# Row sums of two attentions: inversion in compact form by way of DRAM, and partial sums added in PSUM

### What does this kernel compute?

```python
s = jnp.einsum('bhid,bhjd->bhij', q, k) * SCALE      # 2048 queries, 1597 keys, 16 heads of 64
p = jax.nn.softmax(s, axis=-1)
o = jnp.einsum('bhij,bhjd->bhid', p, v)
...
scores = jnp.einsum('bnhd,bmhd->bhnm', q, k) * scale # 2048 queries, 1601 keys, 16 heads of 16
attn = jax.nn.softmax(scores, axis=-1)
out = jnp.einsum('bhnm,bmhd->bnhd', attn, v).reshape(B, N, IMAGE_DIM)
```

### What does the change do?

The sums of a block are written as rows to DRAM and read back with 4 queries on each of 128 partitions, VectorE inverts that small tile, the result is written to DRAM, read back spread over the partitions, and GpSimd multiplies. In the second attention the transposes and the spreading products go. In the first the two halves of the sums are added in PSUM by two pairs of ones products. The first looks wait for the loads of one head only, and in the first network the order of some steps is changed. The diff, cut to its core:

```diff
-    TAIL_AT = {8: "spread"} if own_sum else {4: "sums", 12: "spread"}
-    INVERT_AT = 3
+    TAIL_AT = {8: "spread"} if own_sum else {}
+    INVERT_AT = 20 if own_sum else 10
+    APPLY_AFTER = 4
...
+        recip, compact, inverse = sb("recip", [P, BLK]), sb("compact", [P, hp, TPB]), sb("inverse", [P, hp, TPB])
 
         if own_sum:
-            sums, recip = [sb(f"sums{a}", [P, 2, BLK]) for a in range(ADDERS)], sb("recip", [P, BLK])
+            sums, spread_sums = [sb(f"sums{a}", [P, 2, BLK]) for a in range(ADDERS)], sb("spread_sums", [P, BLK])
         else:
-            outs, by_query = sb("outs", [P, BLK]), sb("by_query", [P, TPB, hp])
+            outs = sb("outs", [P, BLK])
...
+        def apply(pool, n):
+
+            pool.wait_ge(recip_in, n * (16 * hp) + 16 * hp)
+            pool.wait_ge(out_copied, n + 2)
+            cols = bass.ds(n * BLK, BLK)
+            nc.gpsimd.tensor_tensor(attn[:, cols], attn[:, cols] if own_sum else outs[:], recip[:], ALU.mult).then_inc(attn_done, 1)
...
                 with pool.Fori(0, N) as n:
-                    pool.wait_ge(spread_copied, n + 2)
-                    nc.gpsimd.tensor_tensor(attn[:, bass.ds(n * BLK, BLK)], outs[:], spread_sums[:], ALU.mult).then_inc(attn_done, 1)
+                    apply(pool, n)
             if own_sum:
 
                 for a in range(ADDERS):
@@ -830,29 +839,72 @@
                 pool.wait_ge(prepared, 4)
 
                 pool.sem_inc(sums_added[0], ADDS[0])
-                with pool.Fori(0, N) as n:
+                pool.sem_inc(attn_done, 2)
+                for k in range(ADDS[0]):
+                    add_chunk(pool, nc.gpsimd, 0, k, 0)
+                with pool.Fori(0, N - 1) as n:
                     for k in range(ADDS[0]):
-                        add_chunk(pool, nc.gpsimd, 0, k, n)
+                        add_chunk(pool, nc.gpsimd, 0, k, n + 1)
+                        if k == APPLY_AFTER:
+                            apply(pool, n)
+                apply(pool, N - 1)
...
-            start(sp, first_looks[0::2], looks_in)
+            for j in range(2):
+                start(sp, first_looks[j][0::2], looks_in[j])
...
+            def fetch_sums(n):
+
+                if own_sum:
+                    sp.wait_ge(spread_copied, n + 2)
+                else:
+                    sp.wait_ge(out_copied, n + 2)
+                sp.dma_start(rows[0], (spread_sums if own_sum else outs)[0:P:width, :]).then_inc(sums_out, 16)
+                sp.wait_ge(sums_out, n * 16 + 48)
+                sp.dma_start(compact[:], rows[0].rearrange("j (p k) -> p j k", k=TPB)).then_inc(compact_in, 16)
+
+            def spread_inverse(n):
+
+                sp.wait_ge(inverted, n + 1)
+                sp.dma_start(rows[1].rearrange("j (p k) -> p j k", k=TPB), inverse[:]).then_inc(inverse_out, 16)
+                sp.wait_ge(inverse_out, n * 16 + 16)
+                sp.wait_ge(attn_done, n + 2)
+                for j in range(hp):
+                    sp.dma_start(recip[width * j:width * (j + 1), :], rows[1, j].partition_broadcast(width)).then_inc(recip_in, 16)
+
+            sp.sem_inc(sums_out, 32)
+            FETCH_AFTER, SPREAD_AFTER = (1, 4) if own_sum else (0, 2)
+            PER_BLOCK = -(-loads // (BLOCKS - 1))
+            for b in range(1, BLOCKS):
+                fetch_sums(b - 1)
+                spread_inverse(b - 1)
             with sp.Fori(0, groups // 2 - 1) as i:
                 for par in range(2):
-
-                    for d, copy in enumerate(group_copies(i * 2 + 2 + par, par)):
-                        sp.wait_ge(values_done, i * (2 * BLOCKS * KCH) + (BLOCKS * (par + 1) + 1) * KCH + PACED * d)
-                        start(sp, [copy], stacked[par])
+                    nexts = list(enumerate(group_copies(i * 2 + 2 + par, par)))
+                    for b in range(BLOCKS):
+                        n = i * (2 * BLOCKS) + BLOCKS * (par + 1) + b
+                        for k in range(PER_BLOCK):
+                            for d, copy in nexts[PER_BLOCK * b + k:PER_BLOCK * b + k + 1]:
+                                sp.wait_ge(values_done, i * (2 * BLOCKS * KCH) + (BLOCKS * (par + 1) + 1) * KCH + PACED * d)
+                                start(sp, [copy], stacked[par])
+                            if k == FETCH_AFTER:
+                                fetch_sums(n - 1)
+                            if k == SPREAD_AFTER:
+                                spread_inverse(n - 1)
 
             sp.wait_ge(values_done, (BLOCKS * (groups - 1) + 1) * KCH)
             sp.sem_inc(stacked[0], 16 * loads)
+            for b in range(BLOCKS * (groups - 1), BLOCKS * groups + 1):
+                fetch_sums(b - 1)
+                spread_inverse(b - 1)
...
-            def turn_sums(bank, n):
-
-                pe.wait_ge(out_copied, n + 1)
-                for q in range(TPB):
-                    ins = nc.tensor.transpose(ps[:, bank, q * P:(q + 1) * P], outs[:, q * P:(q + 1) * P], mem.ident[:])
-                ins.then_inc(sums_turned, 1)
-
             def spread(bank, n):
 
-                if own_sum:
-                    pe.wait_ge(sums_joined, n + 1)
+                for a in range(ADDERS):
+                    pe.wait_ge(sums_added[a], n * ADDS[a] + ADDS[a])
                     for j in range(2):
-                        ins = nc.tensor.matmul(ps[DH0 * j:DH0 * (j + 1), bank, :], mem.ones[:, 0:DH0], sums[1][:, j, :],
-                                               start=True, stop=True)
-                else:
-                    pe.wait_ge(recip_done, n + 1)
-                    for q in range(TPB):
-                        for j in range(hp):
-                            ins = nc.tensor.matmul(ps[width * j:width * (j + 1), bank, q * P:(q + 1) * P],
-                                                   by_query[:, q, j:j + 1].to_broadcast([P, width]), mem.ident[:],
-                                                   start=True, stop=True)
+                        ins = nc.tensor.matmul(ps[DH0 * j:DH0 * (j + 1), bank, :], mem.ones[:, 0:DH0], sums[a][:, j, :],
+                                               start=(a == 0), stop=(a == ADDERS - 1))
                 ins.then_inc(spread_ready, 1)
...
+                if kind == "look" and i in (0, PER_HEAD):
+                    pe.wait_ge(looks_in[i // PER_HEAD], 16 * len(first_looks[i // PER_HEAD]))
...
-                dve.wait_ge(sums_turned, n + 1)
-                src = ps[:, bank_of("sums", 0), :].rearrange("p (q j r) -> p q j r", q=TPB, j=hp)[:, :, :, 0]
-                nc.vector.reciprocal(by_query[:], src).then_inc(recip_done, 1)
-
-            def normalise(n):
-                dve.wait_ge(spread_copied, n + 2)
-                nc.vector.reciprocal(recip[:], spread_sums[:]).then_inc(recip_done, 1)
-                dve.wait_ge(recip_done, n + 3)
-                dve.wait_ge(out_copied, n + 2)
-                cols = bass.ds(n * BLK, BLK)
-                nc.vector.tensor_tensor(attn[:, cols], attn[:, cols], recip[:], ALU.mult).then_inc(attn_done, 1)
+                dve.wait_ge(compact_in, n * 16 + 16)
+                nc.vector.reciprocal(inverse[:], compact[:]).then_inc(inverted, 1)
 
             def whole_block(n, last=None):
                 adds = 0
                 for k in range(UNITS):
                     reduce_look(k, n + 1)
-                    if not own_sum and k == INVERT_AT:
-                        invert(n)
-
+                    if last is not None and k == INVERT_AT:
+                        invert(last)
                     if own_sum and adds < ADDS[1] and k >= UNITS * (1 + ADDERS * (adds + 1) + 1) // (NS - 1):
                         add_chunk(dve, nc.vector, 1, adds, n)
                         adds += 1
-                if last is not None:
-                    normalise(last)
                 if not own_sum:
 
                     dve.wait_ge(values_done, n * KCH + 2 * KCH)
                     nc.vector.tensor_copy(outs[:], ps[:, O_BANK, :]).then_inc(out_copied, 1)
                 for k in range(adds, ADDS[1] if own_sum else 0):
                     add_chunk(dve, nc.vector, 1, k, n)
-                if own_sum:
-                    for a in range(ADDERS):
-                        dve.wait_ge(sums_added[a], n * ADDS[a] + 2 * ADDS[a])
-                    nc.vector.tensor_tensor(sums[1][:], sums[0][:], sums[1][:], ALU.add).then_inc(sums_joined, 1)
...
@@ first_ffn
                         last = nc.tensor.matmul(ps[:, 4 + v % 2, :], fcT[:, i, f * P:(f + 1) * P], xnT[:, 0, i, :],
                                                 start=(i == 0), stop=(i == DCH - 1))
                     last.then_inc(h_ready, 1)
-                    if b >= 1 and f == TURN_AT:
-                        turn_x(1, b - 1)
 
             def contract(b):
                 pe.wait_ge(h_done, NF * (b + 1))
@@ -1284,9 +1290,10 @@
                 if b + 1 < BLOCKS:
                     project(b + 1)
                 expand(b)
+                contract(b)
```

(57 more changed lines are left out.)

26 lines of the change are left out of this document (10 added, 16 removed).

### Where does the old version spend its time?

How to read it: one execution, slowest core, us unless ns; L and a number is a source line. 1 busy time by engine, 2 the same in 40 slices (tenths; PEclk the granted TensorE clock), 3 DMA queues, 4 the chain that set the end, 5 groups by cost and what they waited for, 6 DMA issues and landing times. The chain is left out here.

```text
span 2534.1 us, 54851 instructions
## 1 busy us (share of the span) xinstructions
PE 2268.5 (90%) x19968; PEld 1181.1 (47%) x19968; DVE 1936.1 (76%) x3327; ACT 1157.4 (46%) x1330; POOL 604.6 (24%) x319
## 2 busy tenths in 40 slices
PE   7997999999999999999989974899999999998936
PEld 4464444444444444444447742344444444445415
DVE  5624789888888888988863764789888899855394
ACT  2112344444444444444431121277776777731492
POOL 0001344444444444444431122000000000040000
PEclk9989899999999999999999997699999999999978
DMA  5421401111111101010010002700101100010000
GB/s 181 170 88 46 84 1 31 29 31 29 27 32 28 32 24 35 23 36 1 1 38 1 13 13 45 115 2 2 39 23 22 40 3 2 2 38 1 1 0 33
DMA packets 59308, 86.26 MB, mean 34 GB/s; under 512 B 8860, under 2 KB 41986, under 8 KB 59108
## 3 DMA queue, kind: packets, MB, share of 16 engines
q1 hardware_dynamic: 50710, 74.95, 10.8%
q10 hardware_dynamic: 8398, 8.25, 1.9%
HBM read 46.50 MB, written 24.09 MB: 28 GB/s over the span
## 5 line engine op out<-in xcount | busy, mean ns | idle before, releaser
L1014 DVE TENSOR_REDUCE a_peaks<-ps 128x1 f32<-128x400 f32 (+1 forms) x2144 | 1107.4, 568 | 188.7 <-PE ps L880 169.7
L1103 ACT ACTIVATE a_probs<-ps 128x1024 f32<-128x1024 f32 x802 | 798.9, 1022 | 648.9 <-PE ps L921 565.7
L880 PE MATMUL ps<-a_kst,a_qst 96*32 96x401 bf16 (+1 forms) x6464 | 750.6, 349 | 104.5 <-DVE a_peaks L1014 60.5
L921 PE MATMUL ps<-a_qst,a_kst 97*32 97x512 bf16 (+2 forms) x6352 | 774.7, 386 | 4.4 <-ACT a_qst L1085 0.8
L934 PE MATMUL ps<-a_probs,a_vst 128*64 128x512 f32 (+2 forms) x3328 | 672.5, 600 | 0.0
L880 PEld LDWEIGHTS ps<-a_kst,a_qst 96*32 96x32 bf16 (+1 forms) x6464 | 263.9, 101 | 533.8 <-DVE a_peaks L1014 311.8
L921 PEld LDWEIGHTS ps<-a_qst,a_kst 97*32 97x32 bf16 (+2 forms) x6352 | 298.3, 104 | 245.2 <-issue 73.1
L790 POOL TENSOR_TENSOR a_sums<-a_sums,a_probs 128x1024 f32<-128x1024 f32 x128 | 314.7, 2459 | 246.0 <-ACT a_probs L1103 246.0
L934 PEld LDWEIGHTS ps<-a_probs,a_vst 128*64 128x64 f32 (+2 forms) x3328 | 190.0, 125 | 88.9 <-issue 39.6
L790 DVE TENSOR_TENSOR a_sums<-a_sums,a_probs 128x1024 f32<-128x1024 f32 x128 | 189.2, 1478 | 0.8 <-ACT a_probs L1103 0.8
L825 POOL TENSOR_TENSOR attn<-a_outs,a_spread_sums 128x512 f32 x16 | 20.5, 1280 | 632.9 <-ACT a_spread_sums L1113 632.9
(11 more groups left out here) (248 smaller groups left out, 1935.8 us busy)
## 6 DMA issues: line engine op xcount, KB each, us to landing
a_qst<-qs_attn SPq DMA_DIRECT2D x44, 256.0 KB
a_vst<-values SPq DMA_DIRECT2D x40, 192.0 KB
a_kst<-keys SPq DMA_DIRECT2D x36, 200.0 KB
keys<-ks SPq DMA_DIRECT2D x8, 800.0 KB, 3.4
values<-vs SPq DMA_DIRECT2D x12, 512.0 KB, 2.7
a_qst<-queries SPq DMA_DIRECT2D x18, 256.0 KB
values<-vc SPq DMA_DIRECT2D x12, 256.0 KB, 2.0
queries<-f_qc SPq DMA_DIRECT2D x24, 128.0 KB, 2.0
```

Of the source, the lines that this page charges most:

```text
L880: ins = nc.tensor.matmul(ps[m0:m0 + narrow, bank, 0:PIECE], qst[0:p1_rows, par, j, 0, query:query + narrow], kst[0:p1_rows, par, j, 0, at: ...
L921: ins = nc.tensor.matmul(ps[m0:m1, S_BANKS + 2 * (st % 2) + q, :], kst[0:rows, par, j, stack, c * P + m0:c * P + m1], qst[0:rows, par, j, ...
L1014: nc.vector.tensor_reduce(peaks[:, j * TPB + t, quarter:quarter + 1], ps[:, bank, 0:PIECE], AX.X, ALU.max).then_inc(look_reduced, 1)
L1103: nc.scalar.activation(probs[0:k, st % ring], ps[0:k, S_BANKS + 2 * (st % 2):S_BANKS + 2 * (st % 2) + 2, :], ACT.Exp, scale=scale).then_in ...
```

### What were the times without the change?

| what | value |
|---|---|
| median of 3 runs | 2536.74 us (2531.6 to 2537.33) |
| the profiled execution, its span | 2536.2 us, 2534.1 us |
| busy over the span: PE, DVE, ACT, POOL | 90%, 76%, 46%, 24% |
| L1014, VectorE, the looks' reductions | x2144, 1107.4 us busy |
| L1103, ScalarE, exponentials (1024 wide) | x802, 798.9 us busy |
| L1057, VectorE, joining add, first attention | x32, 1225 ns each |
| L1033, VectorE, multiplication, first attention | x31, 693 ns each |
| L950, TensorE, ones products, first attention | x132, 33.9 us busy |
| L942, TensorE, transposes of sums, second attention | x68, 12.0 us busy |
| TensorE at L880 waits for loads, first and second attention | 10.7 us and 22.5 us |
| VectorE, 16 looks in a row, second attention | 8.31 us |

### What did the forecast say?

TensorE and VectorE were taken as nearly full where the change acts. 2536.7 - 67 - 28 - 10 + 12 - 3 gave about 2441 us, put at 2448 for new DRAM round-trip waits; range 2405 to 2510, faster 0.88.

### Faster or slower?

The kernel now needs 2.7% less time.

The changed kernel took 2468.06 us (median; 2462.14 to 2470.94) against 2535.74 us (2531.6 to 2537.33) for the kernel before on the same chip: the ratio is 0.9733, 95% interval 0.9711 to 0.9754. The profiled execution of after has a span of 2465.0 us, that of before 2534.1 us, so the two traces differ by 69.1 us. TensorE is busy 91% of the span (before 90%), VectorE 71% (76%), ScalarE 47% (46%), GpSimd 26% (24%).

The account below looks back on a forecast made before the run.

Parts of the forecast that it names:

- First attention: 32 blocks: VectorE's boundary work goes, some 3.2 us a block expected back, net 2.1 us, 67 us in all.
- A second pair of ones products: First attention: the added pair costs 1.02 us a block, as the present pair takes, set against the gain.
- Second attention: 16 blocks: transposes (12.0 us) and spread products (17.9) leave TensorE; VectorE nearly limits the stage, lets through about 28 us.
- Starts: Starts of both attentions: first looks wait for one head's keys only, about 10 us gained.
- Ends: Ahead of each attention's last multiplication: three chained small DMAs of 2 to 3 us each, about 12 us lost.
- strongest case for a slower kernel: Two chained DMAs taking 9 us stall VectorE: some 5 us in all 48 blocks, ending near 2680 us; slower 0.08.
- The reordered network: First network, some steps reordered: perhaps 3 us gained.

### Why was the prediction right in its direction, and which terms were off?

The main cause of the 69.1 us between the two traces is VectorE's work at the block boundary of the first attention, which held TensorE, and behind that wait the clock fell in about half the blocks. The change takes the wide reciprocal (3.34 us), its multiplication (0.69) and the joining add (1.23) from there; TensorE's idle time over 31 blocks fell from 62.9 to 9.2 us, and the blocks by 58.0 us. Each part was run by itself: with only the addition moved to PSUM the kernel took 2496.37 us, its blocks 1.15 us less; with the join put back on VectorE and the rest kept it took 2508.31 us, its blocks 0.67 us less than before; and with reciprocal and multiplication put back on VectorE, unused, 2489.66 us against 2468.06.

The forecast put the kernel at 2448 us with a range of 2405 to 2510; it took 2468.06 us. The range held in part by luck, as the errors have both signs: the second attention gained 21 us less than forecast and the first 9 us less, and the first network between them gained 10 us more.

Point by point:

- **First attention, forecast 2.1 us a block, 67 us in all.** Measured 1.88 us a block, 58.0 us over 31. The mechanism held: VectorE's late work made TensorE wait 1.93 us for it at the boundary. The size was read from one boundary, with a lowered clock behind it, and not each had that. Windows of three neighbouring blocks of before, and TensorE's first late look in the third of them and in the block that follows:

```profile
822.00:854.30 32.30, 30.86 (x228) 14.64 (x224) 27.69 (x41) 15.11 (x17) 15.22 (x7) 0.95 0.19 49
854.30:886.60 32.30, 31.15 (x228) 14.89 (x228) 27.59 (x43) 14.26 (x17) 15.20 (x7) 0.95 0.05 14
886.60:918.90 32.30, 29.47 (x228) 14.45 (x228) 29.18 (x43) 15.85 (x18) 15.21 (x7) 1.00 0.04 8
```

```profile
888.19 0.36 PE L880 MATMUL ps<-a_kst,a_qst 128*64 128x400 bf16 x2 [1.92 <-DVE a_peaks L1014]
...
919.75 0.36 PE L880 MATMUL ps<-a_kst,a_qst 128*64 128x400 bf16 x2 [1.93 <-DVE a_peaks L1014]
```

- The granted clock (the column ahead of the last two) is at 1.00 in the third window and at 0.95 in the other two and in the block that follows them. From the first of these looks to the second are 31.56 us, and from the second to the next 33.26 us: one stretch at 1.2 GHz behind a boundary cost the block 1.7 us. There were 15 such blocks of 31, so the clock alone stands for some 25 of the 58.0 us. A block without it lost 1.26 us by the change (31.56 to 30.30), one with it 2.94 us; the forecast's 2.1 us lies between the two, and that it came near the mean is partly luck. With the addition in PSUM alone the wait of 1.93 us had shrunk to 0.66 us, and the clock fell nowhere in the stage; after the whole change it does not either.
- **A second pair of ones products, forecast 1.02 us a block.** Measured 0.86 us. The 1.02 us are the duration of a pair, and the next product starts ahead of its end: in a block of before the pair began at 924.91 us and the product behind it at 925.78, 0.87 us later.
- **Second attention, forecast 28 us.** This is the step that failed: the 15 blocks gained 6.7 us. The step said that VectorE nearly limits the stage and lets through the relief of TensorE. TensorE's busy time did fall by 14.7 us, but its idle time rose by 8.0. Two things were wrong. The larger is the weave: the program spreads looks and other items evenly over the score and value products, and with two items fewer each look moved. Then a value product of 1.03 us stood between a turned shift and the next look, and VectorE waited 0.63 and 0.25 us a block for looks that had come in time before (its waits of 0.42 and 0.46 us behind the spreading products went in exchange). With the two places kept empty the kernel took 2455.68 us and the 15 blocks 19.2 us less than before the change, about two thirds of the forecast. The smaller is the size: the 28 us are the busy time of the two removed groups of products, some 1.7 us a block, and their last part overlaps the products behind them. Counted from a group's start to the start of the next product they took 0.59 and 0.88 us of a block, 1.5 us together, and with the places kept empty a steady block became 1.4 us shorter (37.6 to 36.2). That VectorE alone sets the period does not hold either: with its copy and its wait of 1.87 us given to ScalarE the kernel still took 2464.09 us, and with 1.7 us of idle products put back on TensorE, 2490.6 us. Both engines are nearly full and wait for each other at several places of the block; which one holds the other is read place by place.
- **Starts, where the first looks wait for the loads of one head only, forecast -10 us.** The second attention's first look came 5.0 us sooner after the last query product, and the first attention's first copy 2.9 us sooner. The latter is no larger than the spread between executions: in the five other traces of the new start it lay between 300.1 and 307.3 us, against 303.4 and 302.2 in two of the old. The two starts were not taken apart by a run.
- **Ends, where a chain of small DMAs stands ahead of the last multiplication, forecast +12 us.** From the last copy of the first attention to the next product 5.7 us were added. In the second, from the last copy to the first product, it was 5.3 us before and 12.2 us after. There the chain of small DMAs can be read, with nothing beside it:

```profile
2155.87 0.69 DVE L1073 COPY a_outs<-ps 128x512 f32<-128x512 f32 x1 [1.87 <-PE ps L982]
2156.59 0.50 SPq L870 DMA_DIRECT2D rows<-a_outs  x1
2158.27 0.37 SPq L872 DMA_DIRECT2D a_compact<-rows  x1
2160.25 0.25 DVE L1058 RECIPROCAL a_inverse<-a_compact 128x16 f32<-128x16 f32 x1 [3.69 <-DMA a_compact<-rows]
2160.53 0.38 SPq L877 DMA_DIRECT2D rows<-a_inverse  x1
2162.80 1.71 SPq L881 DMA_DIRECT2D a_recip<-rows  x4
2166.42 1.26 POOL L812 TENSOR_TENSOR attn<-a_outs,a_recip 128x512 f32 x1 [33.86 <-DMA a_recip<-rows]
2168.03 17.54 PE L1529 MATMUL ps<-attn,w 128*128 128x512 f32 x34 [12.28 <-PEq L743]
```

- These are four chained DMAs, not three as the forecast said: 1.7, 2.0, 2.3 and 3.6 us from issue to the next step, the last with four issues. The forecast had 2 to 3 us each, near the measured ones, and the sum of the ends came out as well (+12.6 us against +12), with one DMA too few in it. The whole stretch behind the last copy grew by 10.3 us, which leaves 3.4 us; TensorE ran at the lower clock behind the second chain (granted clock 0.50 over the first 4 us of the products behind it; 0.66 over the first 4 us of the same products before the change), and no run took that apart. The Trainium skill, in "DMA: Bandwidth & Descriptors", section "Anatomy of one DMA — SWDGE (gpsimd) path", puts the fixed part of a DMA issued by GpSimd at about 2 us, most of it the receipt of the last byte. The first three here, issued from SyncE's queue, took 1.7 to 2.3 us and lie near that figure; no run here shows how the time divides. In the middle of the stages VectorE never stood for the chain: it took up the compact sums, behind the eleventh look in the second attention and the twenty-first in the first, without a wait. The forecast's strongest case for a slower kernel, a chain of 9 us that stops VectorE in each block, did not come: on 46 of 48 occasions the sums had landed, and the two waits (9.68 and 3.69 us) are those at the ends.
- **The reordered network, forecast -3 us.** Measured -13.3 us, and 239 to 242 us instead of 250 to 253 us in every run with the new order. TensorE's turning of the normalised rows waited 33.5 us in all for VectorE before, in four waits, and 17.6 us after, in one; a last wait of some 18 us stands in both, and the other three, 15.3 us together, are gone. The term was under-sized; this was read from the traces and not isolated by a run.

### What carries over to other kernels?

Look at what stands on the critical queue at a block's boundary, and not only at an engine's share of busy time: VectorE lost 5.3 us of work a block, and a block without a lowered clock became only 1.26 us shorter, after paying 0.86 us for the second pair of products; what counts is by how much the work came too late for TensorE. Where the clock had fallen behind that wait, the block became 2.94 us shorter. When items are taken out of a woven order, check where the others have moved: here that took back more than half of the relief in one stage, and two empty places returned 12 us. Take the worth of removed products from their start to the start of the next one, as durations overlap (0.87 us against 1.02 here). A round trip of small rows through DRAM cost VectorE no wait in the middle of the stages, where it is spread over most of a block (from 887.39 to 908.90 us in a block of 30.3 us), and 6 to 7 us at each end, where nothing hides it.

### What did the runs show of the hardware that was not expected?

- An add on VectorE takes 1.22 us by itself and 2.30 us where an add of GpSimd has begun ahead of it and is still at work. In the run with the addition in PSUM alone, GpSimd's two adds ran from 891.75 to 894.85 us, 3.10 us, and VectorE's add from 893.62 to 895.92 us; apart from each other they take 2.60 and 1.23 us in the changed kernel. VectorE's adds took 1486 ns on average in the blocks of before and 1221 ns after, which is 33 of the 181 us that it lost. It goes the other way too: in the first attention VectorE's last add mostly begins first (508.58 us, for 1.24 us) and GpSimd's multiplication then takes 2.27 us (from 508.69 us); its mean there is 2006 ns, and 1278 ns in the second attention, where VectorE does no adds. The Trainium skill, in "SBUF — State Buffer", section "SBUF: two separate sides", says that the two engines share a port pair as an exclusive lock, held for a whole instruction, when VectorE reads two inputs from SBUF; these rows agree.
- Before the change TensorE waited 1.92 to 1.93 us for VectorE at 27 of 31 boundaries of the first attention, and behind 15 of these waits the granted clock fell from 2.4 to 1.2 GHz for a few microseconds. With waits of 0.66 us (the addition in PSUM alone) it fell nowhere. With the join put back in the changed kernel it did not fall behind the waits of 1.52 us, but behind four of the six waits of 2.9 to 3.9 us. So of equal waits of 1.93 us some had a fall behind them and some had none; what decides between them was not found.
- Once in the second attention TensorE stood for 4.06 us at the start of a block with nothing to wait for that the profile shows, and then ran at the lower clock; in the kernel before it stood there for 3.91 us. It is where the program's loop over groups comes round, and that block took 43.85 us before, 44.07 us after and 40.31 us with the join put back, where its neighbours take 37.1 to 37.6 us. The cause was not tested.
